# Another order inside the steps of VectorE, ScalarE and TensorE in a fused recurrent layer with routed experts

### What does this kernel compute?

```python
xn = _layernorm(x, axis=-1)
# recurrent part: key, value, query from xn; phases; running sum in chunks of 64
key_phase   = tanh((xn @ Wk.T + bk) @ Wkp.T + bkp) * phase_scale
query_phase = tanh((xn @ Wq.T + bq) @ Wqp.T + bqp) * phase_scale
mem_real = cumsum_64(value * cos(key_phase)); mem_imag = cumsum_64(value * sin(key_phase))
retrieved = (mem_real * cos(query_phase) + mem_imag * sin(query_phase)) / sqrt(1024)
s = xn + _layernorm(retrieved, ln_g, ln_b) @ Wo.T + bo
# routed part: each chunk of 128 rows picks two of 64 experts by six hyperplanes
proj = xn_chunk.mean(axis=rows) @ hyperplanes
e1 = bits(proj > 0);  e2 = e1 ^ (1 << argmin(abs(proj)))
g = silu(0.5 * (xn_chunk @ expert[e1] + xn_chunk @ expert[e2]))
out = x + s * g
```

### What was edited?

Only the order inside the steps changes; no instruction is added or dropped.

- VectorE: the copy of the routing scores leaves `choose` (subgroup 1) for a function of its own, `take`, in subgroup 0. The sum of the two retrieved parts (`r_add`) follows `retrieve` at once. The statistics (`stats`) come behind it. The centering of the second chunk goes from subgroup 4 to 5, and both centerings come behind `r_stats`.
- ScalarE: `silu` goes from the end of subgroups 3 and 7 to their beginning.
- TensorE: transposes, chunk sums and the routing's projection go from behind the first third of a subgroup to behind the second, `spread` from the second to the third.

```diff
 # ScalarE
+                    if t > 0 and i in (3, 7):
+                        silu(cA + i // 4)
                     if 0 < u <= NU:
                         trigs(u - 1)
...
-                    if t > 0 and i in (3, 7):
-                        silu(cA + i // 4)
 # VectorE
+            def take(t):
+                v.wait_ge(bc_mm, t + 1)
+                if t > 0:
+                    v.wait_ge(idx_set, t)
+                v.tensor_copy(out=lg[:, 0:12], in_=msc[:, BC:BC + 12]).then_inc(pp_set, 1)
+
             def choose(t):
...
-                v.wait_ge(bc_mm, t + 1)
-                if t > 0:
-                    v.wait_ge(idx_set, t)
-                ch.wait()
-                v.tensor_copy(out=f(PP), in_=msc[:, BC:BC + 12]).then_inc(pp_set, 1)
                 v.wait_ge(pp_set, t + 1)
...
-                    if i == 0 and nxt:
-                        stats(2 * t + 2)
-                    if i == 3 and nxt:
-                        stats(2 * t + 3)
                     if 0 < u <= NU:
                         retrieve(u - 1)
+                        r_add(u - 1)
+                    if i == 0 and 0 < t < NT:
+                        take(t)
+                    if i in (0, 3) and nxt:
+                        stats(2 * t + 2 + i // 3)
                     if i == 0 and t > 1:
                         s1(cA - 1)
-                    if i == 4 and 0 < t <= NT:
-                        s1(cA)
-                    if 0 < u <= NU:
-                        r_add(u - 1)
-                    if i == 0 and t > 1:
                         s2(cA - 1)
                         out(cA - 1)
                     if i == 4 and 0 < t <= NT:
+                        s1(cA)
                         s2(cA)
                         out(cA)
-                    if i == 1 and nxt:
-                        center(2 * t + 2)
-                    if i == 4 and nxt:
-                        center(2 * t + 3)
                     if i in (1, 5) and 0 < t <= NT:
                         r_stats(cA + i // 4)
+                    if i in (1, 5) and nxt:
+                        center(2 * t + 2 + i // 4)
+                    if i == 1 and 0 < t < NT:
+                        choose(t)
                     if i == 7 and nxt:
                         proj_mask(t + 1)
-                    if i == 1 and 0 < t < NT:
-                        choose(t)
 # TensorE
-                        if nxt and sub == 0:
+                        if nxt and sub == 1:
                             if i in (2, 5):
                                 x_transpose(2 * t + 2 + i // 4, 0)
...
-                        if sub == 1 and i == 0 and 0 < t < NT:
+                        if sub == 2 and i == 0 and 0 < t < NT:
                             spread(t)
```

More of the change, by code:

```diff
@@ L604, in _ @@
             proj_mask(0)
+            take(0)
             choose(0)
```

### What does the profiler show before the change?

One profiled execution on the slowest core, in us unless ns is written; L12 is line 12 of the kernel. 1 busy time (PEld: TensorE's weight loads), 2 busy tenths in 40 slices (PEclk: granted clock), 3 DMA queues, 4 the chain that ended last, 5 costly groups with the idle time before them and its releaser, 6 DMA issues.

```text
span 1231.4 us, 20471 instructions; the slowest of 8 cores (1216.9 to 1231.4 us)
## 1 busy us (share of the span) xinstructions
PE 1026.9 (83%) x6352; PEld 686.6 (56%) x6352; DVE 785.5 (64%) x1411; ACT 577.9 (47%) x985; POOL 311.5 (25%) x330
## 2 busy tenths in 40 slices
PE   1699878979798897979798897879797987979886
PEld 1344665647465565656475665656474755656552
DVE  2130366776766666776776666767767666667774
ACT  1323454555455454545454544545554554545451
POOL 2001102313232323323133323333132323233221
PEclk9999887989988888988898888889889888889998
DMA  9996803868797887868797887979687978878696
GB/s 193 205 196 100 147 1 66 167 128 172 137 172 154 144 171 142 168 141 169 141 177 126 170 167 131 169 142 171 128 174 139 171 147 158 166 142 156 129 179 133
DMA packets 34238, 184.39 MB, mean 150 GB/s; under 512 B 4180, under 2 KB 4180, under 8 KB 17620
## 3 DMA queue, kind: packets, MB, share of 16 engines
q0 software_dynamic: 22752, 144.71, 69.6%
q1 hardware_dynamic: 11380, 38.38, 9.4%
HBM read 311.01 MB, written 16.78 MB: 266 GB/s over the span
## 4 chain that ended last, share of the span: by engine, by line
PE 51%; issue 21%; DVE 14%; ACT 7%; DMA 3%; POOL 2%; DVEq 1%; SPq 0%; ACTq 0%; POOLq 0%
PE kq L753 11%; PE fps L732 10%; PE msc L693 10%; PE vps L753 6%; PE ops L744 4%; DVE bst L47 3%; PE kq L791 3%; DVE ub L558 3%; PE msc L685 2%; ACT xnbf L314 2%; DMA ring<-ew,idx 2%; PE fps L770 2%; DVE gate L586 2%; PE vps L791 1%; ACT gate L372 1%
## 5 line engine op out<-in xcount | busy, mean ns | idle before, releaser
L732 PE MATMUL fps<-ring,xnT 128*128 128x512 bf16 x1024 | 295.0, 417 | 42.7 <-ACT gate L372 39.4
L339 ACT ACTIVATE trig<-ub 128x512 f32<-128x512 f32 x128 | 80.6, 630 | 379.3 <-DVE ub L558 379.3
L517 DVE SCALAR_TENSOR_TENSOR prod<-vps,cols_sb,trig 128x512 f32<-128x512 f32 x128 | 95.9, 749 | 244.9 <-PE vps L753 226.0
L266 POOL DMA_INDIRECT ring<-ew,idx x128 | 165.9, 1296 | 215.6 <-PE msc L800 102.4
L732 PEld LDWEIGHTS fps<-ring,xnT 128*128 128x128 bf16 x1024 | 106.9, 106 | 133.9 <-issue 72.9
L753 PE MATMUL kq<-xnT,wcq 128*128 128x256 bf16 x1024 | 178.1, 332 | 0.0
L526 DVE TENSOR_TENSOR_SCAN prod<-smask,prod 128x512 f32<-128x512 bf16 x128 | 155.6, 1216 | 0.1
L753 PE MATMUL vps<-xnT,wv 128*128 128x256 bf16 x1024 | 143.2, 286 | 0.3 <-DVE prod L517 0.3
L753 PEld LDWEIGHTS kq<-xnT,wcq 128*128 128x128 bf16 x1024 | 117.4, 118 | 42.1 <-issue 7.8
L744 PE MATMUL ops<-wo,rT 128*128 128x512 bf16 x512 | 135.8, 391 | 3.1 <-DVE dst L572 3.1
L753 PE MATMUL kq<-xnT,wck 128*128 128x256 bf16 x1024 | 135.5, 276 | 1.0 <-DVE rT L631 1.0
(11 more groups left out here) (104 smaller groups left out, 1207.0 us busy)
## 6 DMA issues: line engine op xcount, KB each, us to landing
xs<-x SPq DMA_DIRECT2D x32, 512.0 KB
out<-xs SPq DMA_DIRECT2D x32, 512.0 KB, 9.1
ring<-wkG POOLq DMA_DIRECT2D x1, 2048.0 KB, 22.7
ring<-wkpT POOLq DMA_DIRECT2D x1, 2048.0 KB, 45.4
ring<-wqG POOLq DMA_DIRECT2D x1, 2048.0 KB, 59.5
wv<-wvT POOLq DMA_DIRECT2D x1, 2048.0 KB, 83.2
xs<-woT SPq DMA_DIRECT2D x4, 512.0 KB, 20.9
ring<-ew,idx POOLq DMA_INDIRECT x128, 15.3
```

Source lines behind the costliest of these rows:

```text
L266: g.indirect_dma_start(out=ring[:, (n % NSL) * HALF:(n % NSL + 1) * HALF], out_offset=None, in_=ew_rows, in_offset=IndirectOffsetOnAxis(id ...
L339: s.activation(out=trig[p][:, 512:1024], in_=ub[p][:], func=AF.Abs).then_inc(abs_set, 1)
L517: v.scalar_tensor_tensor(out=prod[:].rearrange("p (a n) -> p a n", n=256), in0=vps[:, 0:256].unsqueeze(1).to_broadcast([128, 2, 256]), sca ...
L732: mm = te.matmul(fps[:, h * 512:(h + 1) * 512], xnT[t % 3][:, j * 256 + k * 128:j * 256 + (k + 1) * 128], ring[:, at:at + 512], start=(p = ...
```

### What were the times without the change?

| what | value |
|---|---|
| median of 3 runs | 1236.34 us (1231.95 to 1292.68) |
| the profiled execution | 1233.09 us; span of the slowest core 1231.4 us |
| TensorE matmuls (PE) | 1026.9 us busy, 83% of the span |
| VectorE (DVE) | 785.5 us, 64% |
| ScalarE (ACT) | 577.9 us, 47% |
| GpSimd (POOL) | 311.5 us, 25% |
| granted TensorE clock, mean of 180 to 1160 us | 0.90 |
| transfers' share of the DMA engines, the same stretch | 0.80 |
| one unit of TensorE (8 projection or 4 piece matmuls) | 0.87 us apart; up to 1.7 us after an idle stretch |
| one chunk sum (16 matmuls) | 3.6 to 3.8 us |

### Did it help?

The kernel now needs 3.2% less time.

The changed kernel takes 0.9684 of the time before, 95% interval 0.9655 to 0.9714: 1193.52 to 1196.81 us in the four runs that the ratio rests on, against a median of 1234.65 us. That is faster by 3.2%, about 39 us, and not quite half of the 84 us forecast. The time that the ratio stands for, 1195.6 us, lies just outside the range of 1108 to 1195 us, and the median of all runs, 1210.12 us, well outside. In some executions of these kernels one die runs at a lower clock, and the ratios leave these out.

The account below looks back on a forecast made before the run. TensorE was taken to set the pace in the main loop, busy 58.49 of 68.30 us a step; a net 5 to 6 us a step over 15 steps, about 84 us, gave 1152 us, range 1108 to 1195.

Parts of the forecast that it names:

- The waits of 123 us go: TensorE's waits for the routing copy (76.3 us), silu (33.6) and retrieved sum (12.8) go nearly whole, about 8.4 us a step.
- About 2 us a step from the clock: TensorE keeps its full clock where it restarted from idle, saving an estimated 2 us or so a step.
- Five microseconds a step come back: New TensorE waits, with restarts at a lower clock, are charged at 5 us a step in all.
- 2.7 us for the norm statistics: At the output projection TensorE arrives after about 11.6 us, the norm statistics end after 14.3: 2.7 us of new wait.
- 3.2 for the centering: Second chunk's centering moves to the end of subgroup 5; TensorE reaches its chunk sum about 3.2 us earlier than that.
- 8.4 + 2 - 5: Per step: 8.4 us of waits removed, about 2 from the clock, 5 charged back; net 5 to 6 us.
- VectorE's first two heavy steps keep their length: Step 0 stays 9.1 us, plus 5.3 in step 1, so norm statistics end about 14.3 us after the first begins.
- the 0.89 forecast: Transfers, 0.81 of the engines' time before, would be near 0.89 and should just hold.

### Why was the prediction wrong: right waits removed, and too little counted back?

**The main cause of what was measured.** The waits aimed at went, and waits of nearly the same length came. The early copy of the routing scores is worth the whole gain by itself: with that copy alone moved the kernel took 1185.1 us, 0.960 of the time before, and with the whole change 0.968. The largest loss that was measured is the centering of the second chunk at the end of subgroup 5: with it put back in subgroup 4 and all else changed the ratio was 0.929, about 1147 us, and a step fell from 64.8 to 60.9 us. Read in that order, the other moves bring another 0.03 of the time before, and the late centering takes 0.04 back.

**The waits of 123 us go: right.** The waits for the copy, the silu and the retrieved sum, 8.99 us in a step, are no longer in the trace.

**About 2 us a step from the clock: right in kind, a little small.** TensorE's busy time in a step fell by 2.6 us, from 58.46 to 55.87. Behind the Gram matmuls' wait of 3.14 us the granted clock is still 0.56 in the mean from 656.57 to 659.65, near the lower of the two levels (1.2 of 2.4 GHz), and 1.00 in the 3.3 us that follow.

**Five microseconds a step come back: this step failed.** The prediction took TensorE as the pacemaker and charged 5 us in all for new waits; its own two terms, 2.7 us for the norm statistics and 3.2 for the centering, already make 5.9. The waits that came, or grew, measure 8.0 us: 3.14 at the Gram matmuls (from whose products VectorE reads the norm statistics) for `s1`, VectorE's addition of the finished output projection; 3.02 at the chunk sum for the centering; 1.28 more at the second transposes; 0.58 at the output projection for the norm statistics. With 8.99 and 2.6 won, 3.6 us a step are left where the forecast's 8.4 + 2 - 5 left 5.4. VectorE also waits 10.0 us for late rows of `x` in two steps of the profiled core. Term by term:

- The centering was priced at 3.2 us and measured 3.0: right.
- The norm statistics were priced at 2.7 us, and `s1` at nothing. Together they measure 3.72 us. With the copy alone moved the norm statistics cost 2.66 us; in the whole change TensorE meets VectorE's lateness one subgroup earlier, at the Gram matmuls. These wait for the retrieved sum and also for `s1`, because they write the PSUM bank that `s1` reads. The prediction counted the retrieved sum only, as the wait's row named it, though `s1` had ended just 0.33 us earlier.
- The premise behind that price, that VectorE's first two heavy steps keep their length, did not hold. The first took 10.6 us (647.73 to 658.30), not 9.1, and the norm statistics ended 15.4 us after it began, not 14.3. With TensorE no longer late, VectorE waits 0.72 us in it for ScalarE, and twice 0.17 us for its own last result.
- The second transposes were not priced. VectorE reaches their statistics later, behind `retrieve` and `r_add`, and the last of GpSimd's three small instructions behind them took 1.54 us beside the next scan, where it took 0.26 before. That it is this stretch of 1.28 us that stands in the wait is read from the trace; no run tested it by itself.

**Why the parts could not be added up.** After the copy moved, VectorE's list and its round trips to ScalarE and GpSimd pace much of a step: up to the norm statistics, and from subgroup 3 to the centering. Between the two VectorE waits 1.29 us for TensorE.

- With the bias addition cut to 8 columns a scan of VectorE fell from 3.4 to 1.2 us in a subgroup where TensorE shows no wait, and a step by 1.1 us in the mean. This rests on the steps and on the cores of one die, since the ratio of the whole kernel, 0.9695, did not move.
- With `s1` put ahead of the statistics the Gram wait fell from 3.1 to 0.8 us, a wait of 3.9 us appeared at the first transposes, and the kernel was slower by about 1%. By the trace GpSimd's stretched instructions, 4.0 us in place of 1.0, have the larger part in that.
- With the silu moved as well as the copy, its 27.7 us of wait became 33.0 us for the routing mask, at no gain.
- With 1.4 us of unused VectorE work added behind the choice of experts a step grew by 1.3 us. This run doesn't show what it was made for: a VectorE instruction behind the added work was stretched by 2.3 us as well.

**Contention that no row of waits names.** The scan of 3.38 us began under GpSimd's 2.36 us bias addition and ended 1.1 us after it; without that addition it takes 1.22 us. In the other direction GpSimd's three 128x1 instructions took 4.0 us in place of 1.0 when the order put them beside `s2`, `out` and a scan. The Trainium skill, page "SBUF — State Buffer", section "Who interferes with whom", says that a VectorE instruction with two inputs in SBUF contends with a GpSimd instruction that reads SBUF. Both cases agree with that: `s2`, `out` and the scan have two such inputs, and beside `s1`, one of whose inputs lies in PSUM, the first two small instructions took their 0.19 and 0.55 us. In the kernel before a rounding was stretched too, from 0.42 to 2.72 us; it has one such input, so that sentence doesn't cover it.

**Transfers.** Their share rose from 0.82 to 0.88 in a step, near the 0.89 forecast, and they held but for the late rows. At steps of 61 us they held less well: the slowest core waited 26.4 us for rows of `x` and ended 40 us after the fastest.

**Left open.** The share of each remaining move (statistics, `r_add`, TensorE's order) was not measured by itself.

### What carries over to other kernels?

A wait's total says how long an engine stood there, not what its removal brings: ask what the engine meets next, and when that will be ready on the engine that then sets the pace. List every semaphore ahead of an instruction, since the row names only the one that came last; the others become the wait once that one is gone. Move one thing at a time and time it: here one move alone brought more than the whole change. Compare also what the other instructions took: an added piece of work can shift an instruction of another engine onto a third one, and then the run measures that.

### What did the runs show of the hardware?

- Tiny GpSimd instructions on 128x1 columns took 0.95 to 1.55 us instead of 0.19 to 0.55 beside two-input VectorE instructions, 3.0 us in all, the larger part of a wait of 3.9 us on TensorE two engines further on.
- The same 2.4 us GpSimd addition stretched VectorE's rounding (2.72 us instead of 0.42) in the kernel before, its scan (3.38 instead of 1.22) after, and, with VectorE 1.4 us later, its retrieved sum too (2.77 instead of 0.43): which instruction pays depends on what the addition meets. What the stretch costs a step was tested in the changed kernel only.
